# A graph attention pass with its group's scans and exponents moved into the next group, and a sort's input arrays loaded earlier

### Which function is being tuned?

```python
e = relu((x[dst] - x[src]) @ theta.T + x[src] @ phi.T)       # layer kind 0, three times
agg = segment_max(e, src)
...
msg = H[src, edge_type] * edge_weight[:, None]               # layer kind 1, twice
agg = segment_sum(msg, dst) / count[:, None]
...
scores = einsum('ehd,ehd->eh', q[src], k[dst])               # attention, once
m = segment_max(scores, dst)
e = exp(scores - m[dst])
sa = e / segment_sum(e, dst)[dst]
agg = segment_sum(v[src] * sa[:, :, None], dst)
```

### What does the change do?

In `attention_pass`, the scans, the exponents and the weighing of group g - 1 run in the iteration of group g: the scans between the second and the third multiplication, the exponents after the fourth, the weighing after the scores of group g. The sums of a group, and their store, move to one iteration later still (g - 2). The marks are spread and turned apart from the scores.

In `edge_order`, which ranks the edges by source at the start of the program, GpSimd now fills and SyncE now loads the four arrays of the sort by target; `edge_pass` of the first maximum layer no longer loads them. There `CountTargets.ahead` comes after the first four groups are folded, followed by the four groups' share of the counting, which had been done beside each fold.

```diff
@@ edge_order
+            columns = ((target.node, given["dst"], ROWS - 1), (target.source, given["src"], ROWS - 1), (target.row, given["edge_type_16"], 0),
+                       (target.weight, given["edge_weight"], 0.0))
+            @block.gpsimd
+            def _(pool):
+                for tile, _, fill in columns:
+                    pool.memset(tile[:], fill).then_inc(padded, 1)
+            @block.sync
+            def _(sp):
+                sp.wait_ge(padded, len(columns))
+                for tile, dram, _ in columns:
+                    sp.dma_start(tile[0:P - 1, :], dram[0:(P - 1) * STEPS].rearrange("(p t) -> p t", t=STEPS)).then_inc(loaded, 16)
+                    sp.dma_start(tile[P - 1:P, 0:TAIL], dram[(P - 1) * STEPS:E].unsqueeze(0)).then_inc(loaded, 16)
+                sp.wait_ge(loaded, 32 * len(columns))
@@ edge_pass, vector
-                if beside:
+                late = bool(beside) and beside.late
+                if beside and not late:
                     dve.wait_ge(loaded, 16 * len(loads))
                     beside.ahead(dve)
                 for h in range(RING):
-                    fold_group(0, h)
+                    fold_group(0, h, alone=late)
+                if late:
+                    beside.ahead(dve)
+                    for h in range(RING):
+                        beside.group(dve, h, h % 2)
@@ relative_block
-            if layer == 0:
-                loads += sort.loads()
@@ attention_pass, sync
-                    if at_least(g, 1):
-                        store(g - 1, (b - 1) % 2)
+                    if at_least(g, 2):
+                        store(g - 2, b % 2)
@@ attention_pass, tensor
                 def do(g, b, i):
-                    for k in range(4):
-                        expand(g, b, k, i)
-                        if k and at_least(g, 1):
-                            sum_up(g - 1, b - 1, k - 1)
-                    if at_least(g, 1):
-                        sum_up(g - 1, b - 1, 3)
+                    scores, sums = at_least(g, 1), at_least(g, 2)
+                    expand(g, b, 0, i)
+                    expand(g, b, 1, i)
+                    if sums:
+                        sum_up(g - 2, b - 2, 0)
+                    if scores:
+                        turn_scores(g - 1, b - 1)
+                    expand(g, b, 2, i)
+                    if sums:
+                        sum_up(g - 2, b - 2, 1)
+                    if scores:
+                        turn_back(g - 1, b - 1)
+                    expand(g, b, 3, i)
+                    if sums:
+                        sum_up(g - 2, b - 2, 2)
+                        sum_up(g - 2, b - 2, 3)
                     if below(g, GROUPS_T - 1):
                         turn_hot(g + 1, b + 1)
-                    turn_scores(g, b)
-                    turn_back(g, b)
+                    turn_marks(g, b)
@@ attention_pass, scalar
                 def do(g, b, i):
+                    spread_mark(g, b)
+                    if at_least(g, 2):
+                        keep_sums(g - 2, b - 2, i, early)
                     if at_least(g, 1):
-                        keep_sums(g - 1, b - 1, i)
+                        raise_scores(g - 1, b - 1)
+                    if at_least(g, 2):
+                        keep_sums(g - 2, b - 2, i, late)
                     if below(g, GROUPS_T - 1):
                         keep_hot(g + 1, b + 1)
-                        spread_mark(g + 1, b + 1)
                     keep_marks(g, b)
-                    raise_scores(g, b)
@@ attention_pass, vector
                 def do(g, b, i):
-                    for k in range(4):
-                        multiply(g, b, k, i)
-                        if at_least(g, 1):
+                    back = at_least(g, 1)
+                    multiply(g, b, 0, i)
+                    multiply(g, b, 1, i)
+                    if back:
+                        scan(g - 1, b - 1)
+                    if below(g, GROUPS_T - 1):
+                        make_hot(g + 1, b + 1)
+                    multiply(g, b, 2, i)
+                    multiply(g, b, 3, i)
+                    if back:
+                        exponents(g - 1, b - 1)
+                    add_scores(g, b)
+                    if back:
+                        for k in range(4):
                             weigh(g - 1, b - 1, k)
-                    if at_least(g, 1) and below(g, GROUPS_T - RING + 1):
-                        look(g - 1 + RING, b - 1)
-                    add_scores(g, b)
-                    if below(g, GROUPS_T - 2):
-                        make_hot(g + 2, b + 2)
-                    scan(g, b)
-                    exponents(g, b)
+                        if below(g, GROUPS_T - RING + 1):
+                            look(g - 1 + RING, b - 1)
```

More of the change, by code:

```diff
@@ L201, in _, with edge_order @@
                 then(nc.vector.tensor_copy(env.piece[1][:], part[:]))
-def edge_order(nc, env, order):
+def edge_order(nc, env, order, target, given):
     col_a1, col_b = env.col_a1, env.col_b
@@ L222, in tile_of @@
             return buffer[:, bass.ds(g * (GROUP * width) + u * width, width)]
-        names = ("hot", "w_ready", "turned", "copied", "counted", "count_kept", "compared", "ranked", "held")
-        with phase(nc, *names) as (hot, w_ready, turned, copied, counted, count_kept, compared, ranked, held), \
+        names = ("hot", "w_ready", "turned", "copied", "counted", "count_kept", "compared", "ranked", "held", "padded", "loaded")
+        with phase(nc, *names) as (hot, w_ready, turned, copied, counted, count_kept, compared, ranked, held, padded, loaded), \
                 nc.Block() as block:
+            columns = ((target.node, given["dst"], ROWS - 1), (target.source, given["src"], ROWS - 1), (target.row, given["edge_type_16"], 0),
[11 more added lines that the diff above has]
+                sp.wait_ge(loaded, 32 * len(columns))
             turn_bank = [env.bank[h][:].bitcast(BF16) for h in range(2)]
@@ L964, in look, with fold_group @@
                     nc.vector.tensor_copy(index[h][:], index_of[:, bass.ds(g * GROUP, GROUP)]).then_inc(indexed, 1)
-                def fold_group(i, h, more=True):
+                def fold_group(i, h, more=True, alone=False):
                     g = RING * i + h
@@ L983, in fold_group @@
                         look(g + RING, h)
-                    if beside:
+                    if beside and not alone:
                         beside.group(dve, g, h % 2)
@@ L1411, in __init__ @@
         self.z, self.col_a, self.col_b = lent.take(STEPS * BITS, BF16), lent.take(STEPS), lent.take(STEPS)
[L1412 to L1419, removed]
     def pad(self, done):
[L1424 to L1427, removed]
+        self.nc.vector.memset(self.z, 0.0).then_inc(done, 1)
 class CountTargets:
+    late = True
     names = ("bits_made", "hot", "turned", "copied", "tallied", "summed", "totalled", "held")
@@ L1488, in ahead @@
             then(nc.vector.tensor_scalar(out=bulk(sort.z, STEPS)[:, :, b], in0=part[:], scalar1=2.0, scalar2=-1.0, op0=ALU.mult, op1=ALU.add))
-        then(nc.vector.tensor_single_scalar(order.row[:], order.source[:], 4, op=ALU.logical_shift_left))
-        then(nc.vector.tensor_tensor(out=order.row[:], in0=order.row[:], in1=sort.kind, op=ALU.bitwise_or))
+        then(nc.vector.tensor_single_scalar(part[:], order.source[:], 4, op=ALU.logical_shift_left))
+        then(nc.vector.tensor_tensor(out=order.row[:], in0=order.row[:], in1=part[:], op=ALU.bitwise_or))
     def group(self, dve, g, h):
@@ L1515 @@
 class PlaceTargets:
+    late = False
     names = ("masked", "hot_tile", "alike", "compared", "code_met", "hot_block", "crossed", "hot_row", "tallied", "running", "added",
@@ L2631, in do @@
                         fetch(g + 1, (b + 1) % 2)
-                    if at_least(g, 1):
-                        store(g - 1, (b - 1) % 2)
+                    if at_least(g, 2):
+                        store(g - 2, b % 2)
                 fetch(0, 0)
                 over_groups(sp, do)
-                store(GROUPS_T - 1, (GROUPS_T - 1) % 2)
+                for g in (GROUPS_T - 2, GROUPS_T - 1):
+                    store(g, g % 2)
                 for h in range(2):
@@ L2680, in sum_up, with turn_marks @@
                                          weighed_rows[b % 2][:, u * ROW:(u + 1) * ROW], start=True, stop=True).then_inc(summed, 1)
-                def turn_scores(g, b):
+                def turn_marks(g, b):
                     pe.wait_ge(spread_marks, g + 1)
@@ L2685, in turn_scores @@
                     if at_least(g, 1):
-                        pe.wait_ge(scanned, 2 * g)
+                        pe.wait_ge(mark_kept, g)
                         pe.sem_inc(held, 1)
@@ L2690, in turn_scores @@
                     last.then_inc(mark_up, 1)
+                def turn_scores(g, b):
                     pe.wait_ge(mark_kept, g + 1)
@@ L2705, in do @@
                 def do(g, b, i):
```

(59 more changed lines are left out.)

### Where does the old version spend its time?

One profiled execution on the slowest core, in us unless ns is written; L12 is line 12 of the kernel. 1 busy time (PEld: TensorE's weight loads), 2 busy tenths in 40 slices (PEclk: granted clock), 3 DMA queues, 4 the chain that ended last, 5 costly groups with the idle time before them and its releaser, 6 DMA issues. The chain is left out here.

```text
span 6827.7 us, 78796 instructions
## 1 busy us (share of the span) xinstructions
PE 3084.9 (45%) x12973; PEld 1829.8 (27%) x12999; DVE 3813.8 (56%) x9383; ACT 1758.2 (26%) x4531; POOL 3197.0 (47%) x3216
## 2 busy tenths in 40 slices
PE   4467100345566666796001795001100157777638
PEld 3333100232243333343000342000100045555415
DVE  8998555467757776544334544344533546565551
ACT  1166000022226663111332211332100013232211
POOL 0000477667747773002776003776377625444430
PEclk9999555655567887898555897555555578888869
DMA  0000355456635553233665333665266428777630
GB/s 3 0 0 27 134 198 193 156 175 203 208 124 188 189 186 104 93 153 127 209 210 186 113 152 134 209 209 170 97 209 210 164 93 281 264 254 263 217 61 19
DMA packets 376599, 1056.28 MB, mean 155 GB/s; under 512 B 73682, under 2 KB 161140, under 8 KB 329876
## 3 DMA queue, kind: packets, MB, share of 16 engines
q1 hardware_dynamic: 211780, 588.53, 22.9%
q0 software_dynamic: 164688, 466.32, 22.6%
HBM read 537.47 MB, written 517.10 MB: 154 GB/s over the span
## 5 line engine op out<-in xcount | busy, mean ns | idle before, releaser
L940 POOL DMA_INDIRECT rows<-typed_table,index x832 | 813.1, 977 | 1183.1 <-DVE index L964 930.3
L940 POOL DMA_INDIRECT out_of<-table,index x936 | 968.4, 1035 | 464.9 <-issue 283.5
L979 DVE SCALAR_TENSOR_TENSOR state<-state,by_target_keep,rows 128x256 f32<-128x256 f32 x1248 | 604.8, 485 | 948.6 <-ACT rows L958 543.4
L940 POOL DMA_INDIRECT rows<-table,index x728 | 727.5, 999 | 317.8 <-issue 221.4
L1109 PE MATMUL bank<-ident,tail 128*128 128x128 f32 x6 | 2.0, 434 | 1658.8 <-PEq L74 1658.8
L2211 PE MATMUL bank<-weights,out_of 128*128 128x512 f32 x1600 | 698.3, 595 | 26.8 <-DVE weights L2259 26.8
L2603 POOL DMA_INDIRECT qv<-qv_table,index x416 | 410.6, 987 | 405.7 <-DVE index L2780 287.1
L979 DVE SCALAR_TENSOR_TENSOR y<-y,by_source_anew,out_of 128x256 f32<-128x256 f32 x897 | 435.4, 485 | 292.1 <-DMA out_of<-table,index 193.6
L958 ACT ACTIVATE rows<-rows,by_target_weight 128x256 f32<-128x256 f32 x832 | 343.0, 494 | 754.5 <-DMA rows<-typed_table,index 754.5
L1739 PE MATMUL bank<-x,marks 128*128 128x416 f16 x1664 | 392.8, 408 | 222.3 <-ACT marks L1753 222.3
L1109 PEld LDWEIGHTS bank<-ident,tail 128*128 128x128 f32 x6 | 0.9, 204 | 1659.9 <-issue 1659.9
(11 more groups left out here) (502 smaller groups left out, 6611.2 us busy)
## 6 DMA issues: line engine op xcount, KB each, us to landing
states<-state SPq DMA_DIRECT2D x195, 1024.0 KB, 4.3
states<-y SPq DMA_DIRECT2D x117, 1024.0 KB, 4.5
typed_table<-staged SPq DMA_DIRECT2D x400, 256.0 KB, 2.0
wide_states<-y SPq DMA_DIRECT2D x52, 1088.0 KB
near<-k_rows SPq DMA_DIRECT2D x416, 128.0 KB
out_of<-table,index POOLq DMA_INDIRECT x936, 2.9
rows<-typed_table,index POOLq DMA_INDIRECT x832, 2.9
rows<-table,index POOLq DMA_INDIRECT x728, 2.9
```

The lines of the kernel that those rows point to most:

```text
L940: pool.indirect_dma_start(out=rows[h][:, u * D:(u + 1) * D], out_offset=None, in_=table, in_offset=bass.IndirectOffsetOnAxis(ap=index[h][: ...
L979: nc.vector.scalar_tensor_tensor(out=state[h][:, u * D:(u + 1) * D], in0=before, scalar=marks[:, bass.ds(g * GROUP + u, 1)], in1=rows[h][: ...
```

### What were the times without the change?

| what | before |
|---|---|
| median of 3 runs | 6839.76 us (6832.01 to 6848.44) |
| profiled execution, its own time | 6829.43 us |
| its span | 6827.7 us |
| busy: VectorE | 3813.8 us (56%) |
| busy: GpSimd | 3197.0 us (47%) |
| busy: TensorE | 3084.9 us (45%) |
| busy: ScalarE | 1758.2 us (26%) |
| key spreads begin to end, attention pass | about 5635 to 6465 us into the span |
| first gather of the first maximum layer | 709.0 us into the span |

### What was expected?

The prediction took the attention pass to be bound by a round trip, then by DMA traffic. The attention pass gives 150 us and the gathers' stall 37 us: 6840 - 150 - 37 = 6653 us; predicted 6655 us, between 6600 and 6735 us.

### Did it help?

Faster: a run takes 2.7% less time than it did.

The changed kernel takes 6654.65 us (median of 4 runs, 6652.57 to 6661.13) against 6840.65 us for the kernel before beside it (6832.01 to 6848.44): a ratio of 0.9727, with a 95% interval of 0.9714 to 0.974, or 186 us less.

The account below looks back on a forecast made before the run.

Parts of the forecast that it names:

- VectorE's idle time is the round trip's: Attention pass: VectorE idles 321 us in 820 us before multiplications, scans and exponents, each time for TensorE; most goes.
- traffic sets the new floor: Attention pass: DMA traffic, 12.2 us a group, bounds it next; at about 92% a group takes 13.2 us.
- the late store: Attention pass: a group's key loads begin only after a store late in the iteration, so full DMA use is not expected.
- a 75% share: Attention pass: two queues hold the DMA engines for 74.9% of the stretch, 12.2 us a group.
- The term: Attention pass: 3.1 us less a group, 161 us over 52 groups, some 10 us given back by drain; net 150 us.
- hiding the round trip is the whole of it: Attention pass: scans between the next group's spreads, weighing behind the scores, remove most of VectorE's idle time; no work removed.
- The sum: Whole kernel: 6840 - 150 - 37 = 6653 us.
- the loads and the bit work stall the gathers for 40.67 us: After its first 32 gathers GpSimd idles while VectorE awaits arrays, then works off bits; removing this counts 37 us.
- the loads cost nothing in their new place: Ranking of edges: the moved loads run under a ranking that VectorE sets, and cost nothing there.
- The gathers should run through: After GpSimd's first 32 gathers: arrays already there, bit work behind four folds, so no stall; 37 us.
- The way to a slower kernel: Attention pass: in-order queues lock against each other, 17.7 us a group instead of 16.3 us, 6876 us; chance 0.03.

### Why was the prediction right?

**Main cause.** The scores' round trip (turned on TensorE, scanned on VectorE, turned back) no longer stands alone at the end of each attention group but runs between the spreads of the next. With that part alone the kernel took 6688.76 us instead of 6833.37 us, 144.6 us of the 186 us; in the traces of the full change the attention pass falls from 859.4 to 725.9 us, 133.5 us.

**That VectorE's idle time is the round trip's: right.** 321 us of idle time in 820 us, at the multiplications, the scans and the exponents, became 202 us in 680 us. Part of it was slow spreads behind the round trip (the clock, below).

**That traffic sets the new floor, at about 92% of the DMA engines: the size nearly right, the reason half right.** 12.2 us of traffic a group and a group time of 13.2 us were forecast; 13.6 us came, at 90.4%. Traffic was not what held it there: every second group waited up to 5.1 us for key loads that began behind a store waiting on sums of the same iteration. With the store one iteration later and the same bytes the group took 12.1 us, with the engines 99% busy, and the kernel 6573.81 us. The forecast had named the late store as the reason for less than full use, and that was right. That the group then came to 12.1 us, next to the 12.2 us worked out from a 75% share, does not show that traffic is the limit: at that pace the SyncE queue, too, issues without a pause, and no run separates the two. The term was forecast at 150 us; in the traces the pass itself gave 131 us (this part alone) and 133.5 us (the full change).

**That hiding the round trip is the whole of it: incomplete.** TensorE's clock was left out. In the kernel before, the granted clock of the pass was 0.83, a mixture of the 1.2 and 2.4 GHz levels: the first eight spread records behind the round trip took 3.4 us with a granted clock of 0.57 over them, and such records took 1.97 us at 1.00 in the changed kernel. They were slow in 50 of 52 groups before and in 25 of 52 after, which makes 43 us, and the granted clock of the pass became 0.92. The kernel before, with its round trip untouched and idle transposes put into TensorE's waits, ran at 0.94 there and took 52 us less. The sum did not suffer, because its group time was taken from the traffic and not from the spreads.

**That the loads and the bit work stall the gathers for 40.67 us, worth 37 us: the size right, the path wrong.** The stall is gone; about 35 us were measured (ratio 0.9779 with the attention pass alone, 0.9727 and 0.9728 with both). That the loads cost nothing in their new place held: the first gather came at 708.0 us, before at 709.0 us. But moving the loads alone, with the bit work still in front of the folds, removes the stall too and gave 0.9774 and 0.9773, which cannot be told from 0.9779. "The gathers should run through" was the step that missed: they do run through, but not at one pace.

The bit work lengthens the gathers beside it wherever it stands: with it in front the first 32 took 48.7 us instead of 38.9 us, with it behind four folds the next 32 took 48.1 us instead of 41.2 us. And the gathers behind the 64th took 445 us at a pace of 64 in 80 us and 472 us at a pace of 60 to 62; both paces came with the bit work in front.

In the two traces compared first the pass's gathers took 59.7 us less (594.6 to 534.9 us): 40.4 us from the gap, 27.0 us from the pace, less 7.7 us for the bit work beside them. By the attention pass 43.8 us were left. Half of the loss is in the next maximum pass, whose program is unchanged: it took 536.5 us instead of 528.6 us. The rest went in pieces of about 2 us and less. In all eight traces that second pass takes 526 to 529 us where the first ended at the slow pace and 534 to 537 us where it ended at the fast one; why was not tried.

**That the sum, 6653 us, lies within 2 us of the measured time is in part luck.** In the traces the attention pass gave 16.5 us less than its 150 us, and the start gave 43.8 us where 37 us were counted, by a pace of the gathers that the forecast did not know of.

**The way to a slower kernel**, in-order queues locking against each other until a group takes 17.7 us, did not come. What came is milder and on another queue: on SyncE's queue the store waited for the sums (89.0 us in 600 us) and the key loads stood behind it. Moving the store alone gave back 1.5 us of the 4.2 us a group (16.3 - 12.1). How much of the store's delay comes from ScalarE keeping the sums behind the exponents was not tried.

### What carries over to other kernels?

Before pipelining a stage, multiply the DMA share by the stage's time per group: 0.75 of 16.3 us gave 12.2 us, and no arrangement here came below 12.1 us. Add up as well what the queue that issues the loads needs for a group: here that was 12.1 us too. When a stage's outputs are put off by one iteration, put off the store as well, or keep it from standing ahead of loads on an in-order queue: one iteration more was worth about 1% (ratio 0.9624 against 0.9727). And after removing a stall, count what comes through per stretch of time, not only the gap: here a pace of 60 instead of 64 gathers in 80 us cost 27 us in one pass, against a gap of 40 us.

### What did the hardware show?

The time of one gather's issue depends on when it starts against a VectorE compare of two SBUF inputs that takes 1.22 us: 0.94 us when it starts 0.12 us before the compare or as it ends, 1.85 us when it starts 0.18 us into it, 1.49 us when it starts 0.55 us into it. The gathers that start 0.08 to 0.63 us into the compare all end 2.04 us after the compare's start. The Trainium skill, SBUF — State Buffer, "Who interferes with whom", says that a VectorE instruction with two SBUF inputs contends with GpSimd instructions that read SBUF, and takes it (as an inference) that such an instruction does not hold up the generation of descriptors. The lengthened gathers here agree with the first, but not every such instruction lengthens a gather: beside the folds, which also read two SBUF inputs and take 0.48 us each, 142 gathers took 0.946 us in the median. Whether the compare holds up the reading of the gather's indices or the generation of its descriptors no run here shows, so the inference stays open.

With 99% busy DMA engines this mixture of gathers, key loads and stores moved 352 GB/s. The Trainium skill, DMA: Bandwidth & Descriptors, "Bandwidth", lists 341 GB/s for one transfer of 1 MB and 425 GB/s for one of 16 MB; the mixture here is near the lower of the two.

Idle transposes on TensorE, work that nobody uses, raised the granted clock of the pass from 0.83 to 0.94 and made a kernel 52 us faster.
